# Products and comparisons that read one operand from PSUM, and a GpSimd pause after every 8 gathers, in a four-layer graph network

## The chip, the cores and the metric

The kernel runs on one core of one Trainium2 chip. The metric is the device time of one execution in microseconds. The kernel before was timed three times; the median is 12,990.34 us.

## The reference

A graph of 12,500 nodes (128 features each) and 200,000 edges, sorted by target node, goes through four layers. After each, the result is added to the node's state and layer-normalised.

- L0: each edge carries `gelu(bn(x[neighbour]) @ W1 + b1)`; here the edges run from target to source, so the sum goes to the source node. The sum is divided by the count, joined with the node's own row and sent through a second matrix.
- L1: each edge computes `relu(concat(x[src], ef * gate) @ Wn1) @ Wn2` with `ef` from 64 edge features and `gate` from the edge weight; summed by target.
- L2: two graph convolutions, `h[src] * dinv[src] * dinv[dst]` summed by target.
- L3: attention with 4 heads of 32. Cut to its core:

```
scores = leaky(q[src]·a_q + k[dst]·a_k) + sum(q[src] * edge_embed[type])
ex     = exp(scores - segment_max(scores, dst)[dst])
alpha  = ex / segment_sum(ex, dst)[dst]
out    = segment_sum(alpha * v[src], dst) @ Wout + bout
```

## The kernel before

**Tiles and passes.** The edges, in order of their target, are cut into 1568 tiles of 128 edges (one edge on each partition). A pass over all of them runs in 49 loop steps (`NPASS`) of two halves `s` = 0 and 1; a half has 16 tiles (`HB`). So a pass has 98 half-passes. Between the passes stand stages over the nodes (`node_layer`, `node_table`, `border_pass`), which the change does not touch.

**A gather pass** (`edge_pass`, run twice, as E2 and E3). GpSimd waits for a half's 16 columns of indices (`idx_ready`), adds one to a semaphore `pause` that nobody waits on, and issues 16 indirect DMAs (line 1230): each fetches 128 rows of a table in HBM to `got`. DVE copies indices and ranks and builds a 0/1 matrix per tile, `onehot[edge, run] = (run number == rank of the edge)`, by 16 comparisons of `iota_run` with a per-partition scalar (line 1244). PE multiplies each tile's matrix by its 128 rows (line 1258), which sums the edges of a run. ACT copies the sums from PSUM, SP stores them. DVE writes the next indices of a half once PE has read that half's `got`.

**The message pass** (L1) is built like it, but with four buffers of 8 tiles (`UT` = 8) in the place of two of 16. GpSimd waits and adds to `pause` once every 8 gathers (lines 1663 to 1666), and each buffer has its own semaphore. DVE there runs among other things `ef` = (PSUM + bias) x `gate` (line 1783) and `m_got` = `m_got` + PSUM (line 1777).

**The scatter pass** (L0, `scatter_pass`) adds rows to one of four arrays in HBM, by the source node, with indirect DMAs that accumulate (line 1474; GpSimd adds to `pause` before each). Two edges of one tile with the same source must not be written twice: `same[a, b]` says that edges a and b share a source (line 1363), and `earlier` = `same` x `tri` (line 1367), with `tri` the strict triangle, marks pairs in which one stands ahead of the other. PE sums it over the edges (line 1401), and an edge that has an earlier one is sent to a spare row. DVE writes the indices of a half (line 1378) only when the scatters of the half before the last are done; PE and ACT build the rows under the same condition.

**The attention pass** (`attention_pass`). When the 16 gathers of a half have landed, DVE computes the scores (lines 2015 to 2024). PE turns them into bank 0, two scans find the running maximum (2030, 2031), and ACT takes the exponent. PE turns `ex` and the maxima into bank 1 (2066, 2067), and ACT copies both behind the messages into `msg[..., F:RW]` (2088). DVE multiplies the gathered values by the weights in 16 products of 128 elements (2041), both operands in SBUF, and then writes the indices of this half's next use (2048). GpSimd meanwhile gathers the other half. PE sums by `onehot` as above (2076) into banks 4 to 7.

**What sets the order around the change.** Each engine runs its own list of instructions in program order; semaphores alone tie them together.
Of the kernel before, what the change touches and what calls it, by code (L numbers as in the profile page):

```python
# [21 lines left out]
TE = 128  # L22
# [56 lines left out]
def build(nc, a, out, ctx):  # L79
# [1136 lines left out]
    def edge_pass(name, tab_in):  # L1216
# [4 lines left out]
        with nc.Block() as block:  # L1221
            @block.gpsimd
            def _(pool):
                with pool.Fori(0, NPASS) as i:
                    for s in range(2):

                        pool.wait_ge(idx_ready[s].sem, idx_ready[s].at(i + 1))
                        pool.sem_inc(pause.sem, 1)
                        for t in range(HB):
                            nc.gpsimd.indirect_dma_start(got[:, s, t, :], None, tab_in, bass.IndirectOffsetOnAxis(  # L1230
                                ap=idx_buf[:, s, t:t + 1], axis=0)).then_inc(gathered[s].sem, 16)

# [64 lines left out]
    def scatter_pass():  # L1297
# [2 lines left out]
        onehot = sb("s_onehot", [TE, 2, HB, TE], BF16, at=buf)  # L1300
        same = sb("same", [TE, 2, HB, TE], BF16, at=buf)
        earlier = sb("earlier", [TE, 2, HB, TE], BF16, at=buf)
        tri = sb("tri", [TE, TE], BF16, at=buf)
        ones_b = sb("ones_b", [TE, 1], BF16, at=buf)
        counts = sb("counts", [TE, 2, 4, TE], at=buf)
        to_add = sb("to_add", [TE, 2, HB, AW], at=buf)
# [4 lines left out]
        with nc.Block() as block:  # L1311
            @block.gpsimd
            def _(pool):
                ch = Chain(pool, pool_chain)
                nc.gpsimd.iota(spare_base[:, :], pattern=[[0, 1]], base=N, channel_multiplier=1,
                               allow_small_or_imprecise_dtypes=True)
                ch.link(nc.gpsimd.memset(tri[:, :], 1.0))
                nc.gpsimd.affine_select(out=tri[:, :], in_=tri[:, :], compare_op=ALU.is_gt, fill=0.0, base=0,
                                        pattern=[[1, TE]], channel_multiplier=-1)
                nc.gpsimd.memset(ones_b[:, :], 1.0)  # L1320
                nc.gpsimd.memset(rows_in[:, :, :, F:AW], 1.0)
                pool_chain.close(ch.n)

        def tile_loads(eng, odd, i, s):

# [4 lines left out]
        with nc.Block() as block:  # L1330
# [10 lines left out]
            def _(dve):  # L1341
                PER = 4
                with dve.Fori(0, NPASS) as i:
                    for s in range(2):
# [13 lines left out]
                        for q in range(4):  # L1358
# [3 lines left out]
                            for t in range(4 * q, 4 * q + 4):  # L1362
# [2 lines left out]
                            ins.then_inc(spread_read.sem, 1)  # L1365
                        dve.wait_ge(spread_read.sem, spread_read.at(4 * (n + 1)))
                        nc.vector.tensor_tensor(earlier[:, s, :, :], same[:, s, :, :],
                                                tri[:, :].unsqueeze(1).to_broadcast([TE, HB, TE]), ALU.mult
                                                ).then_inc(onehot_ready[s].sem, 1)
                        ch.link(nc.vector.tensor_scalar(spare[:, :], src_f[:, s, :], -1.0, spare_base[:, :], ALU.mult, ALU.add))  # L1370

# [592 lines left out]
    def attention_pass(kd_T, kind_T):  # L1964
# [15 lines left out]
        ex = sb("ex", [HT, TE], at=buf)  # L1980
        top_start = sb("top_start", [HT, TE], at=buf)
        runs3_view = runs3.rearrange("(r t) f -> r t f", t=NT)
        with nc.Block() as block:
            @block.gpsimd
            def _(pool):
                with pool.Fori(0, NPASS) as i:
                    for s in range(2):
                        pool.wait_ge(idx_ready[s].sem, idx_ready[s].at(i + 1))
                        pool.sem_inc(pause.sem, 1)
                        for t in range(HB):  # L1990
                            nc.gpsimd.indirect_dma_start(got[:, s, t, :], None, table3, bass.IndirectOffsetOnAxis(  # L1991
                                ap=idx_buf[:, s, t:t + 1], axis=0)).then_inc(gathered[s].sem, 16)

            @block.vector
            def _(dve):
                PER = 7
                for s in range(2):
                    nc.vector.tensor_copy(idx_buf[:, s, :], src_T[:, s * HB:(s + 1) * HB]).then_inc(idx_ready[s].sem, 1)
                with dve.Fori(0, NPASS) as i:
                    for s in range(2):  # L2000
# [3 lines left out]
                        dve.wait_ge(sums_ready[s].sem, sums_ready[s].at(8 * i))  # L2004
                        dve.sem_inc(pause.sem, 1)
                        ch.link(nc.vector.tensor_copy(rank_buf[:, s, :], rank_T[:, halves(i, s)]))
                        for t in range(HB):
                            ins = nc.vector.tensor_scalar(onehot[:, s, t, :], iota_run[:, :], rank_buf[:, s, t:t + 1],
                                                          None, ALU.is_equal)
                        ins.then_inc(onehot_ready[s].sem, 1)  # L2010
                        dve.wait_ge(gathered[s].sem, gathered[s].at(16 * HB * (i + 1)))
                        dve.sem_inc(pause.sem, 1)

# [23 lines left out]

                        dve.wait_ge(c["ef_out"].sem, c["ef_out"].at(n + 1))
                        dve.sem_inc(pause.sem, 1)
                        for t in range(HB):  # L2040
                            ins = nc.vector.tensor_tensor(  # L2041
                                msg[:, s, t, 0:F].rearrange("p (h d) -> p h d", h=H), got[:, s, t, 0:F].rearrange("p (h d) -> p h d", h=H),
                                msg[:, s, t, F:F + H].unsqueeze(2).to_broadcast([TE, H, HD]), ALU.mult)
                        ins.then_inc(c["msg_out"].sem, 1)
                        dve.wait_ge(c["msg_out"].sem, c["msg_out"].at(n + 1))
                        dve.sem_inc(pause.sem, 1)

# [5 lines left out]
            @block.tensor  # L2053
            def _(pe):
                with pe.Fori(0, NPASS) as i:
                    for s in range(2):
                        n = 2 * i + s
                        pe.wait_ge(c["ea_out"].sem, c["ea_out"].at(n + 1))
                        pe.sem_inc(pause.sem, 1)

                        nc.tensor.transpose(bank(0)[0:HT, 0:TE], score[:, :, :].rearrange("p h t -> p (h t)"), ident[:, :]
                                            ).then_inc(c["ea_turned"].sem, 1)
                        pe.wait_ge(c["hid_out"].sem, c["hid_out"].at(n + 1))
# [54 lines left out]
        for s in range(2):  # L2118
# [4 lines left out]
            stored[s].close(16 * NPASS)  # L2123
            loaded[s].close(16 * H * NPASS)
        evacuated[0].close(16 * NPASS)
        for k in ("ea_out", "ea_turned", "hid_ready", "hid_out", "ef_ready", "ef_out", "z_ready", "msg_out"):
            c[k].close(2 * NPASS)
        buf.close()
# [206 lines left out]
```

## Time and profile before

| | us |
|---|---|
| median of three runs | 12,990.34 |
| lowest, highest | 12,974.95, 13,008.91 |
| profiled execution | 12,982.33 |
| its span on the core | 12,980.6 |

| engine | busy us | share of the span |
|---|---|---|
| PE (matmul) | 5369.4 | 41% |
| PE (weight load) | 4271.5 | 33% |
| DVE | 4587.2 | 35% |
| ACT | 2974.1 | 23% |
| POOL (GpSimd) | 9314.1 | 72% |

The order of the stages in the span: node table and setup to some 528 us, scatter pass 528 to 3499, node layer, message pass 3755 to 5714, borders and node layer, plain edge pass E2 5953 to 7941, node table, E3 8144 to 10,133, node layer and attention setup, attention pass 10,566 to 12,673, last node layer.

A line of the profile names the kernel's line, the engine, the operation, the output and the inputs, and then times. "issue" as the end of a wait is time in which the engine waited for nothing that the profile shows. The time of an indirect DMA on POOL is that of the making of its descriptors, not of the transfer. A share of busy time is an average over stages with different limits.

### The profile page before, as it was taken

The numbers are of one execution on the slowest core, as the hardware profiler recorded it, in microseconds if no ns is written. First come the engines' busy times: TensorE is split into PE (matmuls) and PEld (weight loads), VectorE is DVE, ScalarE is ACT, GpSimd is POOL, SyncE is SP. The second block draws the span as 40 slices with busy tenths as digits, with TensorE's granted clock in tenths as the row PEclk, the third lists the DMA queues.
The fourth block names the chain that finished last, engine by engine and source line by source line (L and its number), as shares of the span: only waits on it lengthen the run. The fifth ranks groups of instructions, "written<-read, shape, count | busy, mean of one in ns | idle before, by whom it ended". The sixth has DMA issues, their size and how long they took to land. (4 is left out here: it accounts for less than half of the span.)

```text
span 12980.6 us, 136418 instructions
## 1 busy us (share of the span) xinstructions
PE 5369.4 (41%) x30532; PEld 4271.5 (33%) x30532; DVE 4587.2 (35%) x17146; ACT 2974.1 (23%) x5419; POOL 9314.1 (72%) x8648
## 2 busy tenths in 40 slices
PE   0233333333379999974223223323222323333333
PEld 0232233223255555543222222222222312222222
DVE  4233333333265555543111112211111434444444
ACT  4111111111155545432111110111111212222223
POOL 3688888888637777766777776777777657777773
PEclk6666666666689999986666666666666556666665
DMA  4455555555554444443333334333333433333333
GB/s 151 95 70 69 71 71 68 71 71 70 99 151 136 132 132 134 134 128 104 104 104 101 103 103 113 97 103 103 103 103 103 132 65 108 107 108 108 111 109 79
DMA packets 1282148, 1339.70 MB, mean 103 GB/s; under 512 B 407323, under 2 KB 1113665, under 8 KB 1231888
## 3 DMA queue, kind: packets, MB, share of 16 engines
q0 software_dynamic: 452864, 579.24, 23.5%
q1 hardware_dynamic: 681952, 690.23, 16.5%
q10 hardware_dynamic: 147248, 69.27, 2.1%
q8 instruction: 34, 0.56, 0.0%
q14 instruction: 50, 0.41, 0.0%
HBM read 711.82 MB, written 626.20 MB: 103 GB/s over the span
## 5 line engine op out<-in xcount | busy, mean ns | idle before, releaser
L1230 POOL DMA_INDIRECT E_got<-table,idx_buf x3136 | 2975.2, 949 | 1070.2 <-issue 973.6
L1474 POOL DMA_INDIRECT acc<-to_add,idx_buf x1568 | 2492.9, 1590 | 499.4 <-issue 273.1
L1258 PE MATMUL ps<-E_got,E_onehot 128*128 128x128 f32 x6272 | 1174.4, 373 | 2835.1 <-DMA E_got<-table,idx_buf 2835.1
L1258 PEld LDWEIGHTS ps<-E_got,E_onehot 128*128 128x128 f32 x6272 | 1138.1, 285 | 2871.6 <-issue 2871.6
L1666 POOL DMA_INDIRECT m_got<-table,idx x1568 | 1481.0, 945 | 734.0 <-issue 473.3
L1991 POOL DMA_INDIRECT a_got<-table,idx_buf x1568 | 1595.6, 1018 | 568.3 <-issue 565.3
L1271 ACT ACTIVATE E_sums<-ps 128x512 f32<-128x512 f32 x784 | 468.1, 597 | 3550.3 <-PE ps L1258 3550.3
L1240 DVE COPY idx_buf<-src_T 128x16 int32 x196 | 40.1, 204 | 3214.5 <-PE ps L1258 3206.6
L1409 PE MATMUL ps<-same,s_onehot 128*128 128x128 bf16 x1568 | 225.2, 294 | 1526.6 <-ACT counts L1438 1525.3
L2076 PE MATMUL ps<-a_msg,a_onehot 128*128 128x136 f32 x3136 | 603.5, 366 | 456.1 <-DVE a_msg L2041 408.4
L1438 ACT ACTIVATE counts<-ps 128x512 f32<-128x512 f32 x392 | 233.9, 597 | 2315.2 <-DMA acc<-to_add,idx_buf 2112.4
L2076 PEld LDWEIGHTS ps<-a_msg,a_onehot 128*128 128x128 f32 x3136 | 557.6, 266 | 500.4 <-issue 426.3
L1409 PEld LDWEIGHTS ps<-same,s_onehot 128*128 128x128 bf16 x1568 | 159.2, 133 | 1560.3 <-ACT counts L1438 1547.3
L1244 DVE TENSOR_SCALAR E_onehot<-iota_run,rank_buf 128x128 f32<-128x128 f32 x3136 | 648.6, 299 | 7.2
L1423 PE MATMUL ps<-rows_in,counts 128*128 128x132 f32 x3136 | 621.0, 359 | 3.7
L1423 PEld LDWEIGHTS ps<-rows_in,counts 128*128 128x128 f32 x3136 | 553.7, 261 | 22.8 <-ACT to_add L1454 22.8
L1363 DVE TENSOR_SCALAR same<-ps,src_f 128x128 bf16<-128x128 f32 x1568 | 414.2, 342 | 412.8 <-PE ps L1394 412.8
L1777 DVE TENSOR_TENSOR m_got<-m_got,ps 128x512 f32<-128x512 f32 x392 | 269.3, 687 | 757.0 <-DMA m_got<-table,idx 557.3
L1378 DVE CAST idx_buf<-spare 128x16 int32<-128x16 f32 x98 | 17.1, 175 | 1430.6 <-DMA acc<-to_add,idx_buf 1430.3
L1678 PE MATMUL ps<-m_got,m_onehot 128*128 128x128 f32 x3136 | 456.0, 289 | 74.5 <-ACT m_got L1736 64.5
L2095 ACT ACTIVATE a_sums<-ps 128x272 f32<-128x272 f32 x784 | 311.3, 397 | 748.1 <-PE ps L2076 728.1
L1699 PE MATMUL ps<-ea_T,w_We 64*128 64x512 f32 x784 | 442.3, 644 | 0.2 <-DVE ea_T L1794 0.2
(375 smaller groups left out, 10509.2 us busy)
## 6 DMA issues: line engine op xcount, KB each, us to landing
runs<-E_sums SPq DMA_DIRECT2D x196, 1024.0 KB
runs<-a_sums SPq DMA_DIRECT2D x98, 1088.0 KB
runs<-m_sums SPq DMA_DIRECT2D x98, 1024.0 KB
rows_in<-by_run ACTq DMA_DIRECT2D x800, 64.0 KB
rows_in<-by_run SPq DMA_DIRECT2D x784, 64.0 KB
E_got<-table,idx_buf POOLq DMA_INDIRECT x3136
ea<-edge_attr SPq DMA_DIRECT2D x97, 512.0 KB
L_parts<-acc SPq DMA_DIRECT2D x56, 462.0 KB
```

What stands on the lines that cost most here:

```text
L1230: nc.gpsimd.indirect_dma_start(got[:, s, t, :], None, tab_in, bass.IndirectOffsetOnAxis(ap=idx_buf[:, s, t:t + 1], axis=0)).then_inc(gathe ...
L1244: ins = nc.vector.tensor_scalar(onehot[:, s, t, :], iota_run[:, :], rank_buf[:, s, t:t + 1], None, ALU.is_equal)
L1258: ins = nc.tensor.matmul(b[:, (t % 4) * F:(t % 4 + 1) * F], onehot[:, s, t, :], got[:, s, t, :], start=True, stop=True)
L1271: nc.scalar.activation(sums[:, s, 4 * q:4 * q + 4, :].rearrange("p t f -> p (t f)"), bank(4 * s + q), ACT.Copy).then_inc(evacuated[s].sem, 1)
L1363: ins = nc.vector.tensor_scalar(same[:, s, t, :], bank(4 + q % 2)[:, (t % 4) * TE:(t % 4 + 1) * TE], src_f[:, s, t:t + 1], None, ALU.is_equal)
L1423: ins = nc.tensor.matmul(b[:, (t % 2) * AW:(t % 2 + 1) * AW], counts[:, q % 2, t % 4, :], rows_in[:, s, t, :], start=True, stop=True)
L1474: nc.gpsimd.indirect_dma_start(acc[k], bass.IndirectOffsetOnAxis(ap=idx_buf[:, s, t:t + 1], axis=0), to_add[:, s, t, :], None, compute_op= ...
L1666: nc.gpsimd.indirect_dma_start(got[:, v, t, :], None, tab_in, bass.IndirectOffsetOnAxis(ap=idx4[:, v, t:t + 1], axis=0)).then_inc(gathered ...
L1678: ins = nc.tensor.matmul(bank(5 + r % 2)[:, t * F:(t + 1) * F], onehot[:, r, t, :], got[:, r // 2, (r % 2) * GT + t, :], start=True, stop= ...
L1699: nc.tensor.matmul(bank(2), m["We1"][:, :], ea_T[:, r % 2, :], start=True, stop=True).then_inc(c["hid_ready"].sem, 1)
L1991: nc.gpsimd.indirect_dma_start(got[:, s, t, :], None, table3, bass.IndirectOffsetOnAxis(ap=idx_buf[:, s, t:t + 1], axis=0)).then_inc(gathe ...
L2076: ins = nc.tensor.matmul(bank(4 + q % 4)[:, (t % 2) * RW:(t % 2 + 1) * RW], onehot[:, s, t, :], msg[:, s, t, :], start=True, stop=True)
```

## The change

Four edits. (1) In `edge_pass` and `attention_pass` GpSimd adds to `pause` once more, ahead of the ninth of each 16 gathers. (2) In `scatter_pass` the triangle is held as float, copied once by DVE to PSUM bank 6, and `earlier` reads it from there. (3) In `attention_pass` `iota_run` is copied once to PSUM bank 2, and the 16 comparisons of a half become one instruction over 16 x 128 elements that reads it from there. (4) There also the 16 products of a half become one, which reads the weights where PE left them, in bank 1, with heads and tiles exchanged by its access pattern; PE waits for the product of the half before (`msg_out`) before it writes bank 1 again. ACT's copy of both blocks into `msg` stays.

```
--- before.py
+++ after.py
@@ -1227,6 +1227,8 @@
                         pool.wait_ge(idx_ready[s].sem, idx_ready[s].at(i + 1))
                         pool.sem_inc(pause.sem, 1)
                         for t in range(HB):
+                            if t == HB // 2:
+                                pool.sem_inc(pause.sem, 1)
                             nc.gpsimd.indirect_dma_start(got[:, s, t, :], None, tab_in, bass.IndirectOffsetOnAxis(
                                 ap=idx_buf[:, s, t:t + 1], axis=0)).then_inc(gathered[s].sem, 16)
 
@@ -1300,7 +1302,8 @@
         onehot = sb("s_onehot", [TE, 2, HB, TE], BF16, at=buf)
         same = sb("same", [TE, 2, HB, TE], BF16, at=buf)
         earlier = sb("earlier", [TE, 2, HB, TE], BF16, at=buf)
-        tri = sb("tri", [TE, TE], BF16, at=buf)
+        tri = sb("tri", [TE, TE], at=buf)
+        tri_ps = bank(6)[:, 0:TE]
         ones_b = sb("ones_b", [TE, 1], BF16, at=buf)
         counts = sb("counts", [TE, 2, 4, TE], at=buf)
         to_add = sb("to_add", [TE, 2, HB, AW], at=buf)
@@ -1316,10 +1319,16 @@
                                allow_small_or_imprecise_dtypes=True)
                 ch.link(nc.gpsimd.memset(tri[:, :], 1.0))
                 nc.gpsimd.affine_select(out=tri[:, :], in_=tri[:, :], compare_op=ALU.is_gt, fill=0.0, base=0,
-                                        pattern=[[1, TE]], channel_multiplier=-1)
+                                        pattern=[[1, TE]], channel_multiplier=-1).then_inc(c["pool_setup"].sem, 1)
                 nc.gpsimd.memset(ones_b[:, :], 1.0)
                 nc.gpsimd.memset(rows_in[:, :, :, F:AW], 1.0)
                 pool_chain.close(ch.n)
+
+            @block.vector
+            def _(dve):
+                dve.wait_ge(c["pool_setup"].sem, c["pool_setup"].at(1))
+                nc.vector.tensor_copy(tri_ps, tri[:, :])
+        c["pool_setup"].close(1)
 
         def tile_loads(eng, odd, i, s):
 
@@ -1365,7 +1374,7 @@
                             ins.then_inc(spread_read.sem, 1)
                         dve.wait_ge(spread_read.sem, spread_read.at(4 * (n + 1)))
                         nc.vector.tensor_tensor(earlier[:, s, :, :], same[:, s, :, :],
-                                                tri[:, :].unsqueeze(1).to_broadcast([TE, HB, TE]), ALU.mult
+                                                tri_ps.unsqueeze(1).to_broadcast([TE, HB, TE]), ALU.mult
                                                 ).then_inc(onehot_ready[s].sem, 1)
                         ch.link(nc.vector.tensor_scalar(spare[:, :], src_f[:, s, :], -1.0, spare_base[:, :], ALU.mult, ALU.add))
 
@@ -1980,6 +1989,8 @@
         ex = sb("ex", [HT, TE], at=buf)
         top_start = sb("top_start", [HT, TE], at=buf)
         runs3_view = runs3.rearrange("(r t) f -> r t f", t=NT)
+        weights = bank(1)[:, 0:HT].rearrange("p (h t) -> p t h", h=H)
+        numbers = bank(2)[:, 0:TE]
         with nc.Block() as block:
             @block.gpsimd
             def _(pool):
@@ -1988,12 +1999,16 @@
                         pool.wait_ge(idx_ready[s].sem, idx_ready[s].at(i + 1))
                         pool.sem_inc(pause.sem, 1)
                         for t in range(HB):
+                            if t == HB // 2:
+                                pool.sem_inc(pause.sem, 1)
                             nc.gpsimd.indirect_dma_start(got[:, s, t, :], None, table3, bass.IndirectOffsetOnAxis(
                                 ap=idx_buf[:, s, t:t + 1], axis=0)).then_inc(gathered[s].sem, 16)
 
             @block.vector
             def _(dve):
                 PER = 7
+                nc.vector.tensor_copy(numbers, iota_run[:, :]).then_inc(c["dve_setup"].sem, 1)
+                dve.wait_ge(c["dve_setup"].sem, c["dve_setup"].at(1))
                 for s in range(2):
                     nc.vector.tensor_copy(idx_buf[:, s, :], src_T[:, s * HB:(s + 1) * HB]).then_inc(idx_ready[s].sem, 1)
                 with dve.Fori(0, NPASS) as i:
@@ -2004,10 +2019,9 @@
                         dve.wait_ge(sums_ready[s].sem, sums_ready[s].at(8 * i))
                         dve.sem_inc(pause.sem, 1)
                         ch.link(nc.vector.tensor_copy(rank_buf[:, s, :], rank_T[:, halves(i, s)]))
-                        for t in range(HB):
-                            ins = nc.vector.tensor_scalar(onehot[:, s, t, :], iota_run[:, :], rank_buf[:, s, t:t + 1],
-                                                          None, ALU.is_equal)
-                        ins.then_inc(onehot_ready[s].sem, 1)
+                        nc.vector.tensor_tensor(onehot[:, s, :, :], numbers.unsqueeze(1).to_broadcast([TE, HB, TE]),
+                                                rank_buf[:, s, :].unsqueeze(2).to_broadcast([TE, HB, TE]), ALU.is_equal
+                                                ).then_inc(onehot_ready[s].sem, 1)
                         dve.wait_ge(gathered[s].sem, gathered[s].at(16 * HB * (i + 1)))
                         dve.sem_inc(pause.sem, 1)
 
@@ -2037,11 +2051,9 @@
 
                         dve.wait_ge(c["ef_out"].sem, c["ef_out"].at(n + 1))
                         dve.sem_inc(pause.sem, 1)
-                        for t in range(HB):
-                            ins = nc.vector.tensor_tensor(
-                                msg[:, s, t, 0:F].rearrange("p (h d) -> p h d", h=H), got[:, s, t, 0:F].rearrange("p (h d) -> p h d", h=H),
-                                msg[:, s, t, F:F + H].unsqueeze(2).to_broadcast([TE, H, HD]), ALU.mult)
-                        ins.then_inc(c["msg_out"].sem, 1)
+                        nc.vector.tensor_tensor(
+                            msg[:, s, :, 0:F].rearrange("p t (h d) -> p t h d", h=H), got[:, s, :, 0:F].rearrange("p t (h d) -> p t h d", h=H),
+                            weights.unsqueeze(3).to_broadcast([TE, HB, H, HD]), ALU.mult).then_inc(c["msg_out"].sem, 1)
                         dve.wait_ge(c["msg_out"].sem, c["msg_out"].at(n + 1))
                         dve.sem_inc(pause.sem, 1)
 
@@ -2060,6 +2072,7 @@
 
                         nc.tensor.transpose(bank(0)[0:HT, 0:TE], score[:, :, :].rearrange("p h t -> p (h t)"), ident[:, :]
                                             ).then_inc(c["ea_turned"].sem, 1)
+                        pe.wait_ge(c["msg_out"].sem, c["msg_out"].at(n))
                         pe.wait_ge(c["hid_out"].sem, c["hid_out"].at(n + 1))
                         pe.wait_ge(c["ef_ready"].sem, c["ef_ready"].at(n + 1))
                         pe.sem_inc(pause.sem, 1)
@@ -2123,6 +2136,7 @@
             stored[s].close(16 * NPASS)
             loaded[s].close(16 * H * NPASS)
         evacuated[0].close(16 * NPASS)
+        c["dve_setup"].close(1)
         for k in ("ea_out", "ea_turned", "hid_ready", "hid_out", "ef_ready", "ef_out", "z_ready", "msg_out"):
             c[k].close(2 * NPASS)
         buf.close()
```

## Rows read from the trace of the kernel before

**Rows 1.** The page's first part: busy time, share, instructions of each engine.
```profile
PE 5369.4 (41%) x30532; PEld 4271.5 (33%) x30532; DVE 4587.2 (35%) x17146; ACT 2974.1 (23%) x5419; POOL 9314.1 (72%) x8648
```
**Rows 2.** Busy time by stretch, one for each edge pass.
```profile
core 0: us, PE busy (x) PEld busy (x) DVE busy (x) ACT busy (x) POOL busy (x), PEclk, DMA share, GB/s
528.40:3499.10 2970.70, 1000.57 (x7788) 877.29 (x7787) 945.74 (x3765) 525.01 (x1172) 2492.91 (x1568) 0.63 0.54 70
3755.50:5714.10 1958.60, 1885.83 (x9759) 1110.09 (x9759) 1141.36 (x3125) 977.26 (x1563) 1480.98 (x1568) 0.99 0.45 132
5952.60:7941.10 1988.50, 581.35 (x3104) 563.35 (x3104) 353.96 (x1760) 231.65 (x388) 1487.29 (x1568) 0.62 0.33 103
8143.00:10133.30 1990.30, 581.94 (x3104) 563.96 (x3104) 354.82 (x1764) 231.65 (x388) 1487.90 (x1568) 0.62 0.33 103
10565.70:12673.10 2107.40, 677.83 (x3395) 591.50 (x3395) 967.96 (x4379) 438.44 (x1019) 1595.61 (x1568) 0.64 0.36 107
```
**Rows 3.** Single lines on POOL: count, duration ns as min/median/max.
```profile
L1991 POOL DMA_INDIRECT a_got<-table,idx_buf x1568: 940/944/2729, 10565.7 to 12672.1; - x196
L1474 POOL DMA_INDIRECT acc<-to_add,idx_buf x1568: 1547/1554/2603, 528.4 to 3497.5; - x196
L1230 POOL DMA_INDIRECT E_got<-table,idx_buf x3136: 938/944/1102, 5952.6 to 10132.3; - x196
L1666 POOL DMA_INDIRECT m_got<-table,idx x1568: 940/944/1049, 3755.5 to 5713.1; - x196
```
**Rows 4.** Groups by line on DVE: busy, mean ns, idle before.
```profile
L1777 DVE TENSOR_TENSOR m_got<-m_got,ps 128x512 f32<-128x512 f32 x392 | 269.3, 687 | 757.0 <-DMA m_got<-table,idx 557.3 <-PE ps L1686 197.4 <-issue 1.5
...
L2015 DVE TENSOR_TENSOR picked<-a_got,kind_T 128x64 f32<-128x64 f32 x294 | 58.1, 252 | 878.2 <-DMA a_got<-table,idx_buf 878.2
...
L1378 DVE CAST idx_buf<-spare 128x16 int32<-128x16 f32 x98 | 17.1, 175 | 1430.6 <-DMA acc<-to_add,idx_buf 1430.3 <-DVE spare L1374 0.3
...
L853 DVE TENSOR_TENSOR L2a_tab<-ps,dinv 128x896 f32<-128x896 f32 x14 | 15.3, 1091 | 61.2 <-PE ps L786 61.2
```
**Rows 5.** Order of time, attention pass: start us, us, engine, line.
```profile
10594.66 2.32 POOL L1991 DMA_INDIRECT a_got<-table,idx_buf  x1 [0.30 <-issue]
...
11520.62 3.32 DVE L2041 TENSOR_TENSOR a_msg<-a_got,a_msg 128x128 f32<-128x128 f32 x16 [1.27 <-ACT a_msg L2088]
11520.73 1.00 POOL L1991 DMA_INDIRECT a_got<-table,idx_buf  x1 [0.30 <-issue]
11522.03 2.73 POOL L1991 DMA_INDIRECT a_got<-table,idx_buf  x1 [0.30 <-issue]
...
11525.15 3.23 DVE L2008 TENSOR_SCALAR a_onehot<-iota_run,rank_buf 128x128 f32<-128x128 f32 x16
...
12662.35 1.92 POOL L1991 DMA_INDIRECT a_got<-table,idx_buf  x1 [0.30 <-issue]
```
**Rows 6.** Order of time, scatter pass.
```profile
1512.23 1.55 POOL L1474 DMA_INDIRECT acc<-to_add,idx_buf  x1 [0.30 <-DMA acc<-to_add,idx_buf]
1513.29 1.22 DVE L1367 TENSOR_TENSOR earlier<-same,tri 128x2048 bf16<-128x2048 bf16 x1
1514.10 1.85 POOL L1474 DMA_INDIRECT acc<-to_add,idx_buf  x1 [0.30 <-DMA acc<-to_add,idx_buf]
```
**Rows 7.** Order of time, message pass.
```profile
4501.51 0.75 DVE L1783 SCALAR_TENSOR_TENSOR ef<-ps,w_be,gate 128x512 f32<-128x512 f32 x1
4501.86 0.94 POOL L1666 DMA_INDIRECT m_got<-table,idx  x1 [0.30 <-issue]
```
**Rows 8.** Order of time, POOL, E2's first and last gap, one of attention.
```profile
6093.26 0.95 POOL L1230 DMA_INDIRECT E_got<-table,idx_buf  x1 [0.30 <-issue]
6096.27 0.94 POOL L1230 DMA_INDIRECT E_got<-table,idx_buf  x1 [2.06 <-issue]
...
7802.52 0.94 POOL L1230 DMA_INDIRECT E_got<-table,idx_buf  x1 [2.11 <-issue]
...
12526.40 0.94 POOL L1991 DMA_INDIRECT a_got<-table,idx_buf  x1 [3.46 <-issue]
```

More of the change, by code:

```diff
@@ L1229, in _ @@
                         for t in range(HB):
+                            if t == HB // 2:
+                                pool.sem_inc(pause.sem, 1)
                             nc.gpsimd.indirect_dma_start(got[:, s, t, :], None, tab_in, bass.IndirectOffsetOnAxis(
@@ L1302, in scatter_pass @@
         earlier = sb("earlier", [TE, 2, HB, TE], BF16, at=buf)
-        tri = sb("tri", [TE, TE], BF16, at=buf)
+        tri = sb("tri", [TE, TE], at=buf)
+        tri_ps = bank(6)[:, 0:TE]
         ones_b = sb("ones_b", [TE, 1], BF16, at=buf)
@@ L1318, in _ @@
                 nc.gpsimd.affine_select(out=tri[:, :], in_=tri[:, :], compare_op=ALU.is_gt, fill=0.0, base=0,
-                                        pattern=[[1, TE]], channel_multiplier=-1)
+                                        pattern=[[1, TE]], channel_multiplier=-1).then_inc(c["pool_setup"].sem, 1)
                 nc.gpsimd.memset(ones_b[:, :], 1.0)
@@ L1322, in _ @@
                 pool_chain.close(ch.n)
+            @block.vector
+            def _(dve):
+                dve.wait_ge(c["pool_setup"].sem, c["pool_setup"].at(1))
+                nc.vector.tensor_copy(tri_ps, tri[:, :])
+        c["pool_setup"].close(1)
         def tile_loads(eng, odd, i, s):
@@ L1367, in _ @@
                         nc.vector.tensor_tensor(earlier[:, s, :, :], same[:, s, :, :],
-                                                tri[:, :].unsqueeze(1).to_broadcast([TE, HB, TE]), ALU.mult
+                                                tri_ps.unsqueeze(1).to_broadcast([TE, HB, TE]), ALU.mult
                                                 ).then_inc(onehot_ready[s].sem, 1)
@@ L1982, in attention_pass @@
         runs3_view = runs3.rearrange("(r t) f -> r t f", t=NT)
+        weights = bank(1)[:, 0:HT].rearrange("p (h t) -> p t h", h=H)
+        numbers = bank(2)[:, 0:TE]
         with nc.Block() as block:
@@ L1990, in _ @@
                         for t in range(HB):
+                            if t == HB // 2:
+                                pool.sem_inc(pause.sem, 1)
                             nc.gpsimd.indirect_dma_start(got[:, s, t, :], None, table3, bass.IndirectOffsetOnAxis(
@@ L1996, in _ @@
                 PER = 7
+                nc.vector.tensor_copy(numbers, iota_run[:, :]).then_inc(c["dve_setup"].sem, 1)
+                dve.wait_ge(c["dve_setup"].sem, c["dve_setup"].at(1))
                 for s in range(2):
@@ L2006, in _ @@
                         ch.link(nc.vector.tensor_copy(rank_buf[:, s, :], rank_T[:, halves(i, s)]))
[L2007 to L2010, printed above, removed]
+                        nc.vector.tensor_tensor(onehot[:, s, :, :], numbers.unsqueeze(1).to_broadcast([TE, HB, TE]),
+                                                rank_buf[:, s, :].unsqueeze(2).to_broadcast([TE, HB, TE]), ALU.is_equal
+                                                ).then_inc(onehot_ready[s].sem, 1)
                         dve.wait_ge(gathered[s].sem, gathered[s].at(16 * HB * (i + 1)))
@@ L2039, in _ @@
                         dve.sem_inc(pause.sem, 1)
[L2040 to L2044, printed above, removed]
+                        nc.vector.tensor_tensor(
+                            msg[:, s, :, 0:F].rearrange("p t (h d) -> p t h d", h=H), got[:, s, :, 0:F].rearrange("p t (h d) -> p t h d", h=H),
+                            weights.unsqueeze(3).to_broadcast([TE, HB, H, HD]), ALU.mult).then_inc(c["msg_out"].sem, 1)
                         dve.wait_ge(c["msg_out"].sem, c["msg_out"].at(n + 1))
@@ L2062, in _ @@
                                             ).then_inc(c["ea_turned"].sem, 1)
+                        pe.wait_ge(c["msg_out"].sem, c["msg_out"].at(n))
                         pe.wait_ge(c["hid_out"].sem, c["hid_out"].at(n + 1))
@@ L2125, in attention_pass @@
         evacuated[0].close(16 * NPASS)
+        c["dve_setup"].close(1)
         for k in ("ea_out", "ea_turned", "hid_ready", "hid_out", "ef_ready", "ef_out", "z_ready", "msg_out"):
```

## The prediction

> **What bounds the kernel now.** I first read the busy shares of the page, then the same by stage, then the single instructions of the engine that came out on top. GpSimd is busy 72% of the span and no other engine over 41% [rows 1]. The five edge passes take 11,015.5 of the 12,980.6 us [rows 2]: the scatter pass 2970.7, the message pass 1958.6, the two plain edge passes 1988.5 and 1990.3, the attention pass 2107.4. Each issues 1568 indirect DMAs (98 half-passes of 16 tiles) and waits for little else. One gather takes 944 ns in the median, an accumulating scatter 1554 [rows 3], and between two of them stand 0.30 us. (The message pass gives this more exactly: 1958.6 - 1481.0 = 477.6 us over 1567 pauses between gathers, 0.305 us.) So the ideal lengths are 1568 x 0.944 + 1567 x 0.305 = 1958 us for a gather pass and 1568 x 1.554 + 1567 x 0.305 = 2915 us for the scatter pass. The message pass is at its ideal. What the others have above it is all that this change can take, since it adds and removes no indirect DMA:
>
> - attention: busy 1595.6 - 1480.2 = 115.4 us, idle 511.8 - 477.9 = 33.9 us [rows 2];
> - scatter: busy 2492.9 - 2436.7 = 56.2 us, idle 477.8 - 477.9 = 0;
> - plain edge passes: busy 7.1 and 7.7 us, idle 23.3 us in the first. The second window opens 1.3 us ahead of its first gather, which leaves 23.2 us.
>
> That the issue stream is the bound is also seen from DVE's side: it waits 878.2 us for gathers in the attention pass and 1430.3 us for scatters before it writes the next indices [rows 4].
>
> **What stretches a DMA.** In the attention pass a gather that starts inside the run of 16 products `a_msg` takes 2.73 us and ends 0.82 us after that run's last product [rows 5]: it stood still until DVE was through. Of the 1568 gathers 79 are over 1.5 us (the first and the last of them are in rows 5 too), all inside such a run. Summing every gather's excess over 944 ns by the DVE instruction that covers most of it gives 104.8 us for `a_msg`, 9.0 us for the 16 comparisons `a_onehot`, 1.6 us for all else: together the 115.4 us above. In the scatter pass one scatter in each half-pass meets `earlier` = `same` x `tri`, 1.22 us, and goes from 1.55 to 1.85 us and more [rows 6]. By the same summing these take 55.0 of the 56.2 us.
>
> Both products read two operands from SBUF. The message pass has the counter-example: `ef` (a PSUM and an SBUF operand) runs from 4501.51 to 4502.26, the gather of 4501.86 starts inside it and takes 0.94 us [rows 7]. 342 gathers start inside such an `ef` (98 x 4 of them run), the longest 13 ns over the median, and the longest gather of that pass is 1.049 us [rows 3]. The product `m_got<-m_got,ps`, with the SBUF operand first, covers most of 392 gathers with a total excess of zero.
>
> The Trainium skill (SBUF — State Buffer, section "Who interferes with whom") says the same: a DVE instruction with two SBUF inputs contends with a GpSimd instruction that reads SBUF, one with at most one SBUF input outside the 2-port modes does not. Its remark there speaks against the change: `tensor_tensor` was not seen to stall a DMA, since it takes only the read side of the port while descriptors need the write side. By that remark the products would delay nothing and their rewriting bring nothing; the 2.73 us gather decides against it here.
>
> **Products and comparisons, attention pass.** 16 products become one of 2048 elements with the weights in PSUM; 16 comparisons become one of 2048 with the numbers in PSUM. A float product with a PSUM operand took 687 ns for 512 elements and 1091 ns for 896 [rows 4], so 1.052 ns an element, and 687 + 1536 x 1.052 = 2303 ns for 2048. Products go from 3.32 us [rows 5] to 2.30, comparisons from 3.23 [rows 5] to 2.30. DVE is off the path: it waits 878.2 / 98 = 9.0 us in each half-pass. Should the strided, repeated PSUM operand halve the rate (4.6 us for each), 9.0 us would still cover it. What counts is the blocked gathers: 104.8 + 9.0 = 113.8 us go. Lower bound 0 (the PSUM form blocks as well), upper bound 115.4. I take 113.8, by the `ef` and `m_got` rows. What comes next is the gather itself, at 1.249 us. The added wait of PE for the earlier product stands one half-pass (20 us) behind that product and never ends last. The copy of the numbers into PSUM at the start, and the shorter product at the very end, are about 0.3 and 1.0 us once each: nothing.
>
> **The triangle, scatter pass.** `earlier` loses its bf16 rate: 1.22 to 2.30 us, 98 times, 106 us more DVE time. It is hidden: DVE then waits 1430.3 / 98 = 14.6 us before it may write the indices [rows 4], and PE's counts wait for the same scatters. Were this cover gone, it would cost the 106 us. The product now reads one SBUF operand, so the 55.0 us of stretched scatters go (bounds 0 and 56.2). `tri` as float and its copy to PSUM cost under 1 us once.
>
> **The pause after 8 gathers.** It is one semaphore increment on GpSimd, 294 of them added: 196 in the plain passes, 98 in attention. Cost: there is already one at each half-pass, and the gaps beside it are the same 0.30 us, since the sequencer runs ahead of the gathers; so nothing, and at most a few ns each. Gain: in the three passes with an increment every 16 gathers there is a longer gap behind gather 113, 225 and so on, every 112 gathers: 13 in each pass, 2.03 to 2.24 us in the plain passes and 2.15 to 3.87 in attention, where 0.30 is usual [rows 8]. Each stands behind the first gather of every seventh half-pass. They are the idle excess above: 23.3 + 23.2 + 33.9 = 80.4 us. The message pass issues as many gathers, with an increment every 8, and has no such gap in 1567; the scatter pass, with one before each, has none either. What the gap is no row says. The message pass also differs in having four buffers and four semaphores where the others have two, so the cause can be that instead. Bounds 0 and 80.4 us. I take 80, because the pass with the increment that the change gives the others is the only gather pass without gaps.
>
> **Sum.** 113.8 + 55.0 + 80.4 = 249 us. The profiled execution took 12,982.3 us (span 12,980.6), which gives 12,733. It was 8 us below the median of the three runs shown, 12,990.3, so on their scale 12,741. I say 12,740.
>
> **Rivals.**
> - The pause changes nothing and the gaps stay. For it: the four buffers; a count of 112 that fits nothing else I can see. The time is 12,982 - 169 + 8 = 12,821.
> - Only the pause works; a PSUM operand in these new shapes blocks as before, at the same price. Against it: `ef`, `m_got`. Time 12,910.
> - It does not do what it says: gaps stay and DMAs stay blocked for as long. Time 12,990.
> - Slower, by one mechanism: an instruction with one PSUM operand still takes the port, and is now a single one of 2.3 us. The place is the start of a gather or scatter inside `earlier`, the comparison or the product. A blocked DMA waits until DVE ends, so the loss grows with the square of its length: `earlier` 56 x (2.30 / 1.22)^2 = 199 us, 143 more. The comparison, which lets gathers in between its 16 pieces now (9 us), would cost as much as the product, 1.07 x 2.30 / 3.32 = 0.74 us in each half-pass, 64 more. The product falls to the same, 32 less. Net 175 us, time 13,165 with the gaps left. It decides once the three together hold DMAs for more than today's 169 us, 1.7 us in a pair of half-passes of the two kinds. Against it, again, 342 undelayed gathers.
>
> **Numbers.** Forecast 55%; pause without effect 33%; pause alone 5%; nothing 3%; slower 4%. A measurement tells about 0.3% (39 us) from no change. So faster 93%, same 3%, slower 4%. The range reaches from 20 us below the forecast (the last of the stretches, and chip to chip) over the first rival: 12,720 to 12,835.
>
> **What would show it.** In the attention pass no gather over 1.1 us and a pass length of 1960 us with the gaps gone, some 1990 with them; in the scatter pass all scatters at 1.55 us and 2915 us; in the plain passes 1965 us without gaps, 1989 with. Product and comparison one row each of about 2.3 us, `earlier` 98 times 2.3. I am wrong if long gathers stand beside the new instructions, if the idle time of the plain passes stays at 501 us, or if DVE's wait for the scatters ends and POOL waits for `idx_buf`.

## The result, and the profile after

The changed kernel takes 12,828.42 us (median of four runs, 12,819.43 to 12,833.86), the kernel before 12,988.13. The ratio is 0.9874, 95% interval 0.9858 to 0.9889: 160 us or 1.3% less. That lies in the forecast range, but 88 us above the forecast of 12,740, and 7 us from the first rival, in which the pauses do nothing (12,821). The range held only because it had been drawn to take in that rival; its upper end is 12,835.

Busy time by stretch, one line for each edge pass of the changed kernel, columns as in [rows 2]:

```profile
528.00:3443.80 2915.80, 995.07 (x7788) 872.10 (x7788) 1055.49 (x3765) 523.62 (x1172) 2437.97 (x1568) 0.63 0.55 71
3702.20:5660.30 1958.10, 1883.15 (x9759) 1108.27 (x9759) 1139.72 (x3125) 976.48 (x1563) 1480.52 (x1568) 0.99 0.45 132
5898.40:7888.10 1989.70, 579.49 (x3104) 561.50 (x3104) 354.35 (x1760) 231.64 (x388) 1488.75 (x1568) 0.62 0.33 103
8091.50:10082.10 1990.60, 578.07 (x3104) 560.06 (x3104) 351.74 (x1760) 231.64 (x388) 1489.36 (x1568) 0.63 0.33 103
10514.40:12517.80 2003.40, 700.01 (x3395) 608.92 (x3395) 769.85 (x1456) 438.47 (x1019) 1481.98 (x1568) 0.65 0.38 113
```

Against [rows 2] the scatter pass is 54.9 us shorter, all of it POOL's busy time (2492.9 to 2438.0); the attention pass is 104.0 us shorter, 113.6 of it less busy time (1595.6 to 1482.0), and POOL idles 9.6 us more (511.8 to 521.4). The plain passes did not gain. Their windows less busy time leave 501 us idle before and after, and some 1.5 us of busy time came on top in each. The span fell from 12,980.6 to 12,826.5 us, 154.

Single lines on POOL, minimum, median and maximum in ns, to be laid beside [rows 3]:

```profile
L2004 POOL DMA_INDIRECT a_got<-table,idx_buf x1568: 938/944/1057, 10514.4 to 12516.8; - x196
L1483 POOL DMA_INDIRECT acc<-to_add,idx_buf x1568: 1547/1554/1612, 528.0 to 3442.3; - x196
```

The longest gather fell from 2729 to 1057 ns, the longest scatter from 2603 to 1612. What runs beside them, in order of time (attention pass, changed kernel):

```profile
10641.99 2.29 DVE L2054 TENSOR_TENSOR a_msg<-a_got,ps 128x2048 f32<-128x2048 f32 x1 [1.27 <-ACT a_msg L2101]
10643.16 0.94 POOL L2004 DMA_INDIRECT a_got<-table,idx_buf  x1 [0.32 <-issue]
...
10645.50 2.29 DVE L2022 TENSOR_TENSOR a_onehot<-ps,rank_buf 128x2048 f32<-128x2048 f32 x1
10645.65 0.94 POOL L2004 DMA_INDIRECT a_got<-table,idx_buf  x1 [0.30 <-issue]
10646.90 0.94 POOL L2004 DMA_INDIRECT a_got<-table,idx_buf  x1 [0.30 <-issue]
```

A gather that starts inside the product, and two inside the comparison, take 0.94 us, where the longest beside the products in [rows 5] took 2.73. The instructions on DVE, as groups by line:

```profile
L2022 DVE TENSOR_TENSOR a_onehot<-ps,rank_buf 128x2048 f32<-128x2048 f32 x98 | 224.6, 2292 | 3.4
L2054 DVE TENSOR_TENSOR a_msg<-a_got,ps 128x2048 f32<-128x2048 f32 x98 | 224.2, 2288 | 124.2 <-ACT a_msg L2101 124.2
L1376 DVE TENSOR_TENSOR earlier<-same,ps 128x2048 bf16<-128x2048 bf16 x98 | 224.1, 2287 | 3.3
...
L1387 DVE CAST idx_buf<-spare 128x16 int32<-128x16 f32 x98 | 17.2, 175 | 1283.0 <-DMA acc<-to_add,idx_buf 1282.4 <-DVE spare L1383 0.6
```

All three take 2.29 us. The triangle's 104 us more of DVE time (1224 to 2287 ns, 98 times) came out of DVE's wait for the scatters, 1430.3 before [rows 4], 1282.4 now; most of the rest of that fall is the 55 us by which the pass got shorter. The pass did not feel the longer triangle.

And the gap after 112 gathers is still there, in attention longer than before:

```profile
10653.15 0.94 POOL L2004 DMA_INDIRECT a_got<-table,idx_buf  x1 [0.30 <-issue]
10654.40 0.94 POOL L2004 DMA_INDIRECT a_got<-table,idx_buf  x1 [0.30 <-issue]
10657.34 0.59 DVE L2029 TENSOR_TENSOR picked<-a_got,kind_T 128x64 f32<-128x64 f32 x3 [9.56 <-DMA a_got<-table,idx_buf]
...
10658.93 0.94 POOL L2004 DMA_INDIRECT a_got<-table,idx_buf  x1 [3.59 <-issue]
```

The first row is the last gather of a half; it ends at 10,654.09, and DVE starts on the half's data 3.25 us later. The gap behind the next gather is 3.59 us, 0.34 more. At all 13 gaps of the pass the two differ by 0.33 to 0.35 us (landing 1.91 to 4.08, gap 2.25 to 4.41). The semaphore events of the traces give it more exactly. At all 39 gaps of the three passes, in this kernel and in the one before, POOL starts its next gather 1.80 us (1.798 to 1.800) after the last gather of the half has landed. The landing of the gather issued just ahead of the gap has no such fixed distance (0.40 to 1.62 us in the kernel before). So the start hangs on that half's landing, with 1.80 us in between that no trace explains. Landing took longer at these places than before (gaps 3.67 us in the mean, before 2.93), which makes the 9.6 us.

### The profile page after: what moved, and what is told of

Its sections match the earlier page's. It is cut to its first block and busy times, and to the rows that moved or that the text cites. A ratio compares the mean times of both kernels' runs of the same rounds, so it can differ in the third digit from the quotient of the medians.

```text
span 12826.5 us, 133823 instructions
## 1 busy us (share of the span) xinstructions
PE 5379.1 (42%) x30532; PEld 4276.7 (33%) x30532; DVE 4496.4 (35%) x14208; ACT 2971.9 (23%) x5419; POOL 9146.6 (71%) x8648
## 5 line engine op out<-in xcount | busy, mean ns | idle before, releaser
L1483 POOL DMA_INDIRECT acc<-to_add,idx_buf x1568 | 2438.0, 1555 | 499.7 <-issue 251.2
L2004 POOL DMA_INDIRECT a_got<-table,idx_buf x1568 | 1482.0, 945 | 578.2 <-issue 510.7
L1387 DVE CAST idx_buf<-spare 128x16 int32<-128x16 f32 x98 | 17.2, 175 | 1283.0 <-DMA acc<-to_add,idx_buf 1282.4
```

The source lines that it names most:

```text
L1483: nc.gpsimd.indirect_dma_start(acc[k], bass.IndirectOffsetOnAxis(ap=idx_buf[:, s, t:t + 1], axis=0), to_add[:, s, t, :], None, compute_op= ...
```

## The experiments

**1. Only the PSUM part.** The changed kernel without its pauses:

```
-                            if t == HB // 2:
-                                pool.sem_inc(pause.sem, 1)
```

> The changed kernel without the added pauses. Theory A (the whole gain is that blocked DMAs are free again, the pauses do nothing): 12,828 us as the changed kernel, ratio to the kernel before 0.987 to 0.988; scatters 2438 us busy, attention gathers 1482 us; 13 gaps in each plain pass of 2.0 to 2.2 us, attention gaps of 3.6 us in the mean. Theory B (the pauses give something, or take something back, in the attention pass): attention gaps of about 2.9 us as before the change, total 12,819; or longer gaps and a total over 12,840.

12,822.3 us (12,819.36 to 12,827.2), ratio 0.988 (0.9863 to 0.9896). Attention busy 1482.0, 13 gaps in each of the three passes, 3.56 us in the mean in attention. Theory A holds: the whole gain is in the PSUM part. The longer gaps in attention come with it, and not from the pauses. (Each ratio is to the kernel before as timed beside it: 12,981.66 us for experiments 1 to 3, 12,994.02 for experiment 4.)

**2. Only the pauses,** in the kernel before.

> The kernel before with the added pauses alone. Theory A: no change, ratio 0.999 to 1.001, attention gaps 2.9 us in the mean as before, blocked gathers as before (attention busy 1596 us). Theory B (pauses act on the gaps): the attention gaps move towards 3.7 us, total some 10 us longer, or they vanish (80 us less), which the changed kernel has made unlikely.

12,984.16 us, ratio 1.0 (0.9991 to 1.001). All gaps stay, at the same gathers; 3.10 us in the mean in attention. 294 more increments cost nothing that can be measured and bring nothing. Attention's busy time is 1600.7 us here, 5.1 us more than in [rows 2], of which 4.8 are at the products, and 90 gathers are held there for 79. DVE's instructions in that pass are the same as before, so 5 us more or less in this sum between two kernels say little.

**3. The same instructions, all operands in SBUF.**

```
-        tri_ps = bank(6)[:, 0:TE]
+        tri_ps = sb("tri_copy", [TE, TE], at=buf)[:, :]
-        numbers = bank(2)[:, 0:TE]
+        numbers = sb("numbers", [TE, TE], at=buf)[:, :]
-                            weights.unsqueeze(3)...
+                            msg[:, s, :, F:F + H].unsqueeze(3)...
```

> The changed kernel's single comparison, single product and float triangle, but with the numbers, the weights and the triangle in SBUF (no pauses added). Theory A (what blocks a DMA is a second SBUF operand, not the number of instructions): all three hold DMAs until they end, and longer than in the kernel before where they are longer: scatter busy 2437 + about 200 = 2640 us, attention busy over 1560 us, total slower than before, 13,000 to 13,200 us. Theory C (merging 16 instructions into one is what frees the gathers): attention busy about 1482 us, total about 12,830 plus what the triangle costs.

13,166.63 us, ratio 1.0143 (1.0126 to 1.0159): slower than before, and 344 us slower than experiment 1, from which it differs only in where three operands lie. Groups by line on POOL:

```profile
L1481 POOL DMA_INDIRECT acc<-to_add,idx_buf x1568 | 2535.3, 1617 | 499.5 <-issue 265.8 <-DMA acc<-to_add,idx_buf 211.0 <-ACT to_add L1461 22.7
L1999 POOL DMA_INDIRECT a_got<-table,idx_buf x1568 | 1746.9, 1114 | 558.2 <-issue 558.2
```

and one scatter in order of time:

```profile
576.81 2.29 DVE L1374 TENSOR_TENSOR earlier<-same,tri_copy 128x2048 bf16<-128x2048 bf16 x1
576.88 3.65 POOL L1481 DMA_INDIRECT acc<-to_add,idx_buf  x1 [0.30 <-DMA acc<-to_add,idx_buf]
...
580.84 1.55 POOL L1481 DMA_INDIRECT acc<-to_add,idx_buf  x1 [0.31 <-issue]
```

`earlier` is as long as in the changed kernel and the scatter takes 3.65 us for 1.55. That `earlier` is as long also says that its slower rate comes from the float triangle, not from PSUM. Theory C falls. Summed over the gathers of the attention pass, those beside the comparison are 142.7 us over the usual time (9.0 in the kernel before, in 16 one-operand pieces), those beside the product 117.9 (104.8). So one long comparison is only a good idea with its operand in PSUM. The scatters lost 98 us to `earlier`, where I had expected about 200. In nearly every half-pass a scatter still starts inside `earlier` and is held to its end, but 92 of these 97 start 1.0 to 1.5 us into its 2.29 us, so they lose 0.8 to 1.15 us each and not 2.1.

**4. One operand in PSUM, still 16 products.** From the kernel before, with the same added wait of PE as in the change:

```
-                                msg[:, s, t, F:F + H].unsqueeze(2)...
+                                weights[:, t, :].unsqueeze(2)...
```

> The kernel before with one edit: each of the 16 products reads its weights from PSUM, still 16 instructions. Theory A (a second SBUF operand is what holds a gather): attention busy 1596 - 105 = 1491 us, no gather over 1.1 us, comparisons still cost their 9 us; total 105 us less less up to 10 us of longer gaps, 12,880 to 12,890. Rival (the run of 16 short instructions holds it whatever they read): attention busy 1596, total as before.

12,894.35 us (12,878.53 to 12,906.05), ratio 0.9927 (0.991 to 0.9943). The median is 4 us above the range expected. The attention pass, and its gathers:

```profile
10557.60:12569.10 2011.50, 675.78 (x3395) 588.85 (x3395) 958.79 (x4379) 438.39 (x1019) 1491.49 (x1568) 0.65 0.38 112
L1992 POOL DMA_INDIRECT a_got<-table,idx_buf x1568: 938/944/1099, 10557.6 to 12568.2; - x196
```

Busy 1491.5 us, no gather over 1.1 us: 104.1 us less by this operand alone, without merging anything. The gaps are longer here too, 3.57 us in the mean. The scatter pass, which this edit does not touch, has 45.1 us of stretched scatters for the 55.0 of before: such a sum can come out 10 us apart between two kernels.

**5. The comparison alone,** merged and with the numbers in PSUM, from the kernel before.

> The kernel before with one edit: the single comparison with the numbers in PSUM. By the sum over the gathers of the trace it is worth 9 us: attention busy 1587 us, the 2.7 us gathers beside the products stay. If the blocked gathers only move elsewhere: busy 1596.

One run, 12,975.21 us. Attention busy 1593.8 us: 1.8 us less, not 9. The gathers beside the comparison have no excess now, but those beside the untouched products have 111.9 us for 104.8. One reading is that what one instruction releases shifts the next gather into the other. It is not shown: experiment 2 had 109.6 us there with nothing released. With the products changed too, the comparison is worth 9.5 us (1491.5 to 1482.0 between experiments 4 and 1).

**6. The gaps: waits, semaphores, runs.** All further kernels are experiment 1 with edits to who waits for what. Those of experiments 6 to 9 were timed once each, so they are read by the passes of their traces and not by their totals. The core of this one, from a longer edit; `again` is set in E2, `sems` is 4 in E3:

```
+                            if t == HB // 2 and (again or units == 2):
+                                pool.wait_ge(second.sem, second.at(i + 1))
...
+                            g = gathered[2 * s + t // 8 if sems == 4 else s]
```

> As e1, and for the cause of the gap after every 112 gathers three things, one in each pass. E2: GpSimd waits once more on the (fulfilled) semaphore of the indices ahead of the ninth gather. E3: four landing semaphores of 8 gathers each instead of two of 16, no added wait. Message pass: it waits for two units at once and issues 16 gathers in a row. The gap of 2.1 us is as long as the last gather needs to land, so something waits for all gathers at once. Theory W (a wait every 8 gathers prevents it): no gaps in E2, gaps in E3, gaps in the message pass. Theory S (semaphores): gaps in E2, none in E3, none in the message pass. Theory L (it depends on how far GpSimd's sequencer is ahead when the 113th gather comes): gaps in E2 and E3 as before, none in the message pass, which is further ahead.

Busy time by stretch: the message pass, E2, E3.

```profile
3699.50:5659.40 1959.90, 1883.84 (x9759) 1107.81 (x9759) 1140.02 (x3125) 975.54 (x1562) 1480.87 (x1568) 0.99 0.45 132
5895.30:7885.50 1990.20, 576.00 (x3104) 558.01 (x3104) 352.66 (x1760) 231.64 (x388) 1488.99 (x1568) 0.63 0.33 103
8090.80:10055.00 1964.20, 727.76 (x3120) 675.04 (x3120) 351.69 (x1760) 232.83 (x390) 1486.61 (x1568) 0.58 0.33 104
```

E2 keeps its 13 gaps, E3 has none and is 26 us shorter, and the message pass, with 16 gathers in a row, has none at these places (only one of 1.74 us after its first 16 gathers). It is the landing semaphores and not the waits; but E3's indices also came earlier here.

**7. Earlier indices apart from semaphores.**

> In e4 the gaps left the pass with four landing semaphores of 8 gathers each. But there PE also began its first 8 tiles earlier, so the next indices came some two gathers earlier. This one takes the two apart. E2: indices and waits in units of 8, so that GpSimd's sequencer is earlier, with two landing semaphores of 16. E3: the same units, four semaphores, PE waits for both before its first tile. Attention: four semaphores, DVE waits for both, indices as before. Theory S (the gathers on one semaphore matter): 13 gaps of 2.1 us in E2, none in E3, none in attention (pass length 1960 instead of 2003 us). Theory L (a stall of fixed length that an earlier sequencer hides): no gaps in E2 and E3, gaps in attention as before.

POOL in order of time, E2 (earlier indices, two semaphores):

```profile
6034.04 0.94 POOL L1236 DMA_INDIRECT E_got<-table,idx_buf  x1 [0.30 <-issue]
6037.11 0.94 POOL L1236 DMA_INDIRECT E_got<-table,idx_buf  x1 [2.12 <-issue]
```

13 gaps of 2.12 us in E2, none in E3 (1966.2 us) nor in attention (1959.9 for 2001.9). Theory L falls.

**8. What 112 counts.** E2 gathers 15 of 16 tiles, E3 8 of 16, and the rest is multiplied with another tile's rows.

> What the period of 112 counts. E2 gathers only the first 15 tiles of each half, E3 only the first 8; the tiles left out are multiplied with another tile's rows, so the sums are other ones. Two landing semaphores as in the changed kernel. If it counts gathers (a ring that fills): in E2 a gap every 105 to 112 gathers wherever that falls, in E3 every 112 gathers, 14 halves. If it counts half-passes: a gap every 7 halves in both, 105 and 56 gathers. If it is the run of 16 gathers onto one semaphore: E3 without gaps.

None of the three as stated. E3 has gaps of 2.2 to 3.8 us after the gathers 112, 224, 336, 448, 560 and 672 of the pass (counted from 0), so every 14 halves and with only 8 gathers in a row. (Shorter ones of up to 1.3 us stand between them: with half the gathers the indices come late.) E2 has none at all: with 15 a half no multiple of 112 below 1470 falls on the start of a half. E3's first gap, behind the first gather of its half 15:

```profile
8099.74 0.95 POOL L1236 DMA_INDIRECT E_got<-table,idx_buf  x1 [0.82 <-DVE idx_buf L1254]
8102.91 0.95 POOL L1236 DMA_INDIRECT E_got<-table,idx_buf  x1 [2.23 <-issue]
```

With halves of 16 and of 8, then, it counts gathers and not half-passes. That it strikes only where the count meets the first gather of a half is what fits E2 as well; E2 is the only pass that tells.

**9. Four semaphores in other shares.**

> E2: four landing semaphores, 8 gathers in a row on each, PE waits for both before its first tile, so that nothing else differs from the changed kernel. E3 and attention: four semaphores, taken in turns, so that a half's 16 gathers alternate between two. Theory S as the number of semaphores in use: no gaps in any of the three, pass lengths of 1965, 1965 and 1960 us. Theory S as the number of gathers in a row: no gaps in E2; with turns none either (one in a row). Theory L: gaps as before in all.

1964.6, 1965.8 and 1960.0 us, no gap in any. Blocks of 8 or turns, it makes no difference, and an earlier start of PE is not needed.

> The PSUM part without pauses, and again for the gaps: E2 puts the first 15 gathers of a half on one landing semaphore and the last on a second, E3 the first on one and the other 15 on a second (four in all each, PE waits for both). If four semaphores are enough whatever their share: no gaps in either, 1965 us each. If what waits is the semaphore of the last gathers issued before the 113th: gaps of 2.1 us stay in E2, E3 or both. Attention keeps two semaphores and its gaps.

1969.0 and 1967.7 us, no gaps, while attention on two semaphores keeps 13. Even one gather on a semaphore of its own is enough.

**10. The PSUM part with four landing semaphores in all three passes.**

```
-                                ap=idx_buf[:, s, t:t + 1], axis=0)).then_inc(gathered[s].sem, 16)
+                                ap=idx_buf[:, s, t:t + 1], axis=0)).then_inc(gathered[2 * s + t // 8].sem, 16)
```

> The PSUM part of the change, no added pauses, four landing semaphores of 8 gathers each in both plain passes and in attention. If theory S holds in attention as it did in E3: 26 + 26 + 44 = 96 us less than the changed kernel, 12,730 us, ratio to the kernel before 0.980. If attention keeps its gaps: 12,775.

12,724.37 us (12,720.2 to 12,726.4, five runs), ratio 0.9797 (0.9783 to 0.981). E2, E3 and attention:

```profile
5893.00:7858.20 1965.20, 728.60 (x3120) 675.37 (x3120) 348.94 (x1760) 232.83 (x390) 1487.60 (x1568) 0.58 0.33 104
8059.00:10022.90 1963.90, 727.93 (x3120) 675.05 (x3120) 352.50 (x1760) 232.83 (x390) 1486.33 (x1568) 0.58 0.33 104
10452.80:12412.50 1959.70, 706.59 (x3395) 615.29 (x3395) 767.72 (x1456) 438.29 (x1018) 1482.04 (x1568) 0.65 0.39 115
```

It is 98 us under experiment 1, and 261 us (2.0%) under the kernel before, which took 12,985.53 beside it. Of the 98 us, 89.4 are idle time of the three passes with gaps (23.4, 23.8 and 42.2); the rest lies outside them, in small amounts. It does what the pauses had been credited with. Every edge pass is now within 8 us of the ideal length worked out in the prediction, 1958 us for the gathers and 2915 for the scatters.

## Why the prediction was right or wrong

- *The bound.* Right: every microsecond gained is in POOL's issue stream, and DVE's changes in length show nowhere else.
- *Attention, blocked gathers.* Forecast 113.8 us, measured 113.6 of busy time; the products' 104.8 came as 104.1 (experiment 4). For the comparison's 9.0 alone experiment 5 gave 1.8, which is within what such sums vary by. One reading of the prediction was too simple: that a gather which starts inside the run of 16 products stands still until DVE is through. In the trace of before 212 gathers start inside such a run. Those that start in its first 1.3 us lose 0.15 us at most, as the 1.00 us gather of [rows 5] shows; the 79 that were held start 1.41 to 2.43 us into it. The sum was right because it added up the gathers as measured.
- *Scatter pass.* Forecast 55.0, measured 54.9. The cover held, with 13 us a half-pass left.
- *DVE's durations.* Forecast 2303 ns, measured 2287 to 2292. The strided, repeated PSUM operand costs nothing beside a plain one. The Trainium skill (VectorE: DVE Perf Modes, section "Why PSUM operands drop a tier") says that a PSUM operand takes a float operation to the 1x mode. The 1224 ns before and 2287 after of `earlier` do not test it: the triangle also became float, and experiment 3 has 2.29 us with that float triangle in SBUF.
- *What blocks.* Experiment 3 against 1 and experiment 4 show it: a second SBUF operand. (Counted again in the trace, 367 gathers start inside an `ef`, not 342, and `m_got` covers most of 390, not 392; none of them is held.) The Trainium skill (SBUF — State Buffer, section "Who interferes with whom") has the rule that a DVE instruction with two SBUF inputs contends with a GpSimd instruction that reads SBUF; the products and the triangle agree in experiments 1, 3 and 4. Its remark that `tensor_tensor` was not seen to stall a DMA does not hold for an indirect one: 3.65 us for 1.55.
- *The pause.* Wrong, and this is the step that failed: "I take 80, because the pass with the increment that the change gives the others is the only gather pass without gaps". It gave nothing, and 80.4 of the 249 us fell away; the prediction's own sign of being wrong, 501 us idle in the plain passes, came true. The message pass differed from the others in its increments, its four buffers and its four semaphores; the prediction named all three and chose the first. The experiments give the gaps to the landing semaphores: with four of them, and still two buffers, all gaps went, 89 us of idle time. The kernel before already held a second witness. The scatter pass, which the prediction counted for the increments, also uses four landing semaphores (`scattered`, one for each array), so both passes without gaps had four and all three with gaps had two.
- *Left out:* the gaps in attention grew by 9.6 us in sum. I had counted them as fixed; their length follows the landing of the half before. The attention pass therefore took 2003 us, where some 1990 had been said for the case with gaps. The growth is of the size of the 7 us by which the first rival's 12,821 is short, but it cannot be put down to it: experiment 1 has gaps nearly as long and took 12,822.3.
- *The slower rival.* Its mechanism is real for SBUF operands: 13,167 us in experiment 3, against the 13,165 of the text. That the two agree is chance: the scatters lost less than worked out (98 us for 199), the comparison and the product more (142.7 and 117.9 for 73 each). The rival's text speaks of the square of the length, but its sum squares only for `earlier` and goes in proportion for the other two; neither held. What a long instruction costs hung on how far into it the DMA started, and each nearly always caught one: 97 or 98 times in 98 half-passes.

Open: what the count of 112 is, and how a third and fourth landing semaphore avoid the wait. The runs show the condition (two semaphores, a multiple of 112 gathers on the start of a half) and the length (until 1.80 us after the half before has landed), not the mechanism. Nor is it shown why the landings at those places took longer once the gathers ran freely.

## What to carry to other kernels

Where GpSimd's indirect DMAs are the bound, look at their single durations, not at the mean. One that is stretched to the end of a DVE instruction is blocked by it, and moving one of that instruction's two SBUF operands to PSUM frees it. That pays even if DVE itself gets slower, as long as DVE has time to spare, as its 9 to 15 us of waiting in each half-pass were here. When a stage has something that its neighbour lacks, list everything in which the two differ before one of them gets the credit; here each could have been tried apart in one pass of one kernel.

## What the runs showed of the hardware that was not expected

- With two landing semaphores GpSimd stood still behind gather 113, 225 and so on of a pass, until 1.80 us after the half before had landed: 2.0 to 2.24 us in the plain passes with 16 gathers a half, 2.08 to 4.77 in attention, over all kernels timed here. With four semaphores it never did, in blocks of 8, in turns, or shared 15 to 1.
- A DVE instruction of 2.29 us with two SBUF operands held one scatter for 2.1 us; with one of them in PSUM it held none of the 122 scatters that started inside it in 98 half-passes.
- Sixteen back-to-back products of 0.28 us with two SBUF operands let through every gather that started in their first 1.3 us, and held 79 that started 1.41 to 2.43 us into the run until the last product was through. One long product with two SBUF operands held every one that started inside it (97 in experiment 3). Sixteen comparisons with one SBUF operand delayed a gather by 0.2 us at most.
